# Two experts' weight merges moved from the routing stage into the self-attention ahead of it

**Profiler page.** The page is one execution under the profiler, slowest core; times in us unless marked ns, Lnnn a source line. Parts: engine busy times, 40 slices in busy tenths (PEclk is TensorE's granted clock), DMA queues, the critical chain, the costliest instruction groups (busy, mean ns, idle before and its releaser), DMA issues. The chain is left out here.

```text
span 3045.3 us, 60184 instructions
## 1 busy us (share of the span) xinstructions
PE 2595.1 (85%) x23772; PEld 1537.6 (50%) x23772; DVE 2202.2 (72%) x5675; ACT 1549.1 (51%) x2508; POOL 877.3 (29%) x631
## 2 busy tenths in 40 slices
PE   0398998998898899899899889997999694899997
PEld 0144554555454454455455445554666573465654
DVE  3687877978878788787787877874666633668875
ACT  1565765665666576476576666742333111334342
POOL 1533233333433433324333343311000123413100
PEclk6699999999999999999999999998989697999998
DMA  3234055055044214405505503313310275211100
GB/s 96 59 115 105 9 160 119 2 139 146 1 123 110 54 56 127 105 7 162 119 2 140 141 7 114 104 36 117 116 32 22 73 229 166 76 40 44 49 21 21
DMA packets 154229, 256.00 MB, mean 84 GB/s; under 512 B 26687, under 2 KB 99032, under 8 KB 145368
## 3 DMA queue, kind: packets, MB, share of 16 engines
q1 hardware_dynamic: 150878, 243.77, 28.9%
q0 software_dynamic: 3072, 8.39, 0.8%
HBM read 156.34 MB, written 95.79 MB: 83 GB/s over the span
## 5 line engine op out<-in xcount | busy, mean ns | idle before, releaser
L894 ACT ACTIVATE eb<-bank,small 128x512 f32<-128x512 f32 x512 | 353.1, 690 | 559.9 <-DVE junk L947 557.3
L820 PE MATMUL bank<-kT,qbd 128*32 128x512 f16 x6144 | 431.4, 387 | 55.4 <-ACT eb L894 55.4
L947 DVE TENSOR_SCALAR_CACHE_REDUCE junk<-bank 128x512 f16<-128x512 f32 x512 | 350.8, 685 | 172.4 <-PE bank L820 157.9
L840 PE MATMUL bank<-feat,kron 128*128 128x512 f16 x1536 | 424.2, 386 | 2.0 <-issue 2.0
L956 DVE SCALAR_TENSOR_TENSOR pb<-bank,eb 128x512 f32<-128x512 f32 x512 | 350.5, 685 | 11.5 <-issue 10.0
L961 DVE TENSOR_SCALAR pb<-pb,small 128x512 f32<-128x512 f32 x512 | 322.8, 631 | 18.0
L852 PE MATMUL bank<-ident,pb 128*128 128x128 f32 x2048 | 319.7, 280 | 18.1 <-DVE pb L961 17.8
L852 PEld LDWEIGHTS bank<-ident,pb 128*128 128x128 f32 x2048 | 256.5, 144 | 139.4 <-DVE pb L961 61.0
L906 ACT ACTIVATE ptT<-bank 128x512 f32<-128x512 f32 x512 | 305.6, 597 | 8.0 <-PE bank L852 8.0
L862 PE MATMUL bank<-ptT,vv 128*64 128x64 f32 x8192 | 281.0, 230 | 0.7 <-ACT ptT L906 0.7
L838 PE MATMUL bank<-sepB,sepA 128*128 128x512 f16 x512 | 201.8, 394 | 89.6 <-DVE pb L956 86.4
(11 more groups left out here) (298 smaller groups left out, 4345.5 us busy)
## 6 DMA issues: line engine op xcount, KB each, us to landing
feat_scratch<-stage SPq DMA_DIRECT2D x64, 1024.0 KB, 6.2
feat<-feat_scratch SPq DMA_DIRECT2D x64, 1024.0 KB, 10.9
stage<-in_boxT SPq DMA_DIRECT2D x32, 256.0 KB, 16.4
w1e<-in_w1T SPq DMA_DIRECT2D x8, 1024.0 KB, 6.3
w2e<-in_w SPq DMA_DIRECT2D x8, 1024.0 KB, 9.7
stage<-in_ctxT SPq DMA_DIRECT2D x8, 512.0 KB, 21.8
stage<-in_boxT SPq DMA_DIRECT2D x32, 128.0 KB, 14.2
xin<-in_x SPq DMA_DIRECT2D x8, 512.0 KB, 11.9
```

Of the source, the lines that this page charges most:

```text
L820: last = pe.matmul(Sb[t % 2][32 * i:32 * i + 32, :], qbd[:, g, x, i, j, :], kT[:, y, 4 * g + i, :], start=(x == y), stop=(x == 1))
L840: last = pe.matmul(G, kron[:, x, HT * g:HT * (g + 1), :].rearrange("p h i -> p (h i)"), feat[:, q % SLOTS, j, y, :], start=False, stop=(x ...
L894: act.activation(eb[:, t % 2, :], Sb[t % 2][:, :], ACT.Exp, bias=small[:, t % 2, 3:4], scale=LOWER).then_inc(s["exp"])
L947: dve.tensor_scalar(junk[:, t % 2, :], Sb[t % 2][:, :], -LOWER, None, ALU.mult, ALU.min, accum_out=small[:, t % 2, 3:4]).then_inc(s["top"])
```

**Timings so far.**

| what | value |
|---|---|
| median of 3 runs | 3051.45 us (3051.38 to 3059.16) |
| profiled execution | 3047.11 us, its span 3045.3 us |
| mean granted TensorE clock | 0.935 |
| busy over the span | PE 2595.1 us (85%), DVE 2202.2 (72%), ACT 1549.1 (51%), POOL 877.3 (29%) |
| end of the self-attention (last logits copied) | 2409.3 us |
| routing stage, up to the first instruction of layer 1 | 2410.1 to 2551.4 us |
| 2470 to 2490 us | PE busy 19.32 of 20 us, granted clock 0.93 |

**Reference program.**

```python
def _moe(x, wg, w1, b1, w2, b2):       # E = 8, FF = 1024, D = 256, S = 4096
    gates = jax.nn.softmax(xf @ wg, axis=-1)
    idx = jnp.argmax(gates, axis=-1)
    mask1 = jax.nn.one_hot(idx, E, dtype=x.dtype)
    loc = jnp.sum((jnp.cumsum(mask1, 0) - 1.0) * mask1, -1).astype(jnp.int32)
    keep = loc < cap
    slot = jnp.where(keep, idx.astype(jnp.int32) * cap + loc, E * cap)
    disp = jnp.zeros((E * cap, D), x.dtype).at[slot].set(xf, mode='drop')
    h = jnp.einsum('ecd,edf->ecf', disp, w1) + b1[:, None, :]
    y = (jnp.einsum('ecf,efd->ecd', h, w2) + b2[:, None, :]).reshape(E * cap, D)
    return jnp.where(keep[:, None], gate_val[:, None] * y[jnp.minimum(slot, E * cap - 1)], 0.0)

y1 = _ln(x + _mha(x, in_proj_w, in_proj_b, out_proj_w, out_proj_b), ln1_g, ln1_b)
y2 = _ln(y1 + _moe(y1, wg, w1, b1, w2, b2), ln2_g, ln2_b)
```

**Change tried.**

- Experts 0 and 1 are merged in the self-attention: expert 0's first half at step N = 32 ahead of the transposes of that step, its second half and expert 1's first half behind the work of N = 34. They write the PSUM banks F1 and F0, which the front of the self-attention has left. Expert 1's second half is the first thing that TensorE does in the routing stage.
- VectorE weighs experts 0 and 1 in four portions of four instructions at N = 16 to 19, into the last expert's part of `w12`, which holds nothing else by then.
- The load of expert 2 is issued in the self-attention, ahead of the last four stores of y1; the later loads keep their rule.
- Each bias product stands one merge later: behind merge x comes bias x - 1. Those of experts 0 and 1 stand ahead of merge 2.
- The counts for the slots use banks 1 and 0 alone; the first part of layer 1's products moves from behind merge 1 to behind merge 2, its second part behind merge 3, and the sums of layer 1's eight `wl` parts behind the weighing of expert 2.

```diff
--- before.py
+++ after.py
@@ -1128,6 +1128,9 @@
                 m = Signals(nc, ctx, "w_in late_in blank blanked stored ready x_in0 x_in1 x_in2 x_in3 stat0 aggr0 root0 z zb z_tr "
                             "zT q_mm q_out k_out v_mm v S max exp rec prob p_tr pt pv ov wo_mm r stat1 aggr1 root1 norm y y_tr "
                             "yT lg_mm lg", "m_")
+                r = Signals(nc, mid, "wl_in even_in odd_in step gate_exp hot count_mm wl_sum merge_mm "
+                            "merged b1w w12_mm b12_mm w12_out b12_out send_at sent got_even got_odd got_tr got_ev made_mm made "
+                            "back_even back_odd pair list_tr list list_out list_in back_tr", "r_", m)
                 Se, So, Tp, Op, W0, W1, F0, F1 = bank
                 BQ = COLS.index(("b_in", 0))
@@ -1139,6 +1142,32 @@
                         sp.wait_ge(m["r"], 4 * (j - 3))
                     for t in range(4):
                         sp.dma_start(zz[:, j % 4, t, :], strip(x1_dram, 4 * j + t)).then_inc(m[f"x_in{j % 4}"], 16)
+                def expert_sp(x):
+                    landed = r[("even_in", "odd_in")[x % 2]]
+                    sp.wait_ge(r["b1w"], FF // P * (x - 1))
+                    sp.wait_ge(r["w12_mm"], x - 1)
+                    for dst, src in ((w1e, "w1T"), (w2e, "w2")):
+                        sp.dma_start(dst[x % 2][:, :, :], o(src)[x].rearrange("(k p) d -> p k d", p=P)).then_inc(landed, 16)
+                def merge_pe(out, x, c):
+                    return matmul(out[:, c * D:(c + 1) * D],
+                                  [(w1e[x % 2][:, k, c * P:(c + 1) * P], w2e[x % 2][:, k, :]) for k in range(FF // P)])
+                def weigh_dve(x, w, steps):
+                    for k in steps:
+                        if k == 0:
+                            dve.tensor_scalar(w, w2e[x % 2][:, 0, :], b1c[:, x, 0:1], None, ALU.mult).then_inc(r["b1w"])
+                        else:
+                            dve.wait_ge(r["b1w"], FF // P * x + k)
+                            dve.scalar_tensor_tensor(w, w2e[x % 2][:, k, :], b1c[:, x, k:k + 1], w, ALU.mult,
+                                                     ALU.add).then_inc(r["b1w"])
                 def mha_sp():
                     load_sp(0)
@@ -1168,6 +1197,8 @@
                     for j in range(NB):
                         if j + 4 < NB:
                             load_sp(j + 4)
+                        if j == NB - 1:
+                            expert_sp(2)
                         sp.wait_ge(m["y"], 4 * (j + 1))
                         for u in range(4 * j, 4 * j + 4):
                             sp.dma_start(strip(y1_dram, u), rows[:, u, :]).then_inc(m["stored"], 16)
@@ -1276,7 +1307,14 @@
                     for N in STEPS:
                         if 0 <= N < NTT:
                             scores_pe(N)
+                        if N == NTT:
+                            pe.wait_ge(m["v"], 2 * NB)
+                            pe.wait_ge(m["late_in"], 256)
+                            merge_pe(F1, 0, 0)
                         beside(front_pe, back_pe, N)
+                        if N == NTT + 2:
+                            merge_pe(F1, 0, 1).then_inc(r["w12_mm"])
+                            merge_pe(F0, 1, 0)
                         if 0 <= N - 1 < NTT:
                             turn_pe(N - 1)
                         if 0 <= N - 2 < NTT:
@@ -1424,6 +1462,12 @@
                         if 0 <= N - 1 < NTT:
                             prob_dve(N - 1)
                         beside(front_dve, back_dve, N)
+                        if N == NTT // 2:
+                            dve.wait_ge(m["late_in"], 256)
+                            dve.wait_ge(m["blanked"], 32)
+                        if 0 <= N - NTT // 2 < 4:
+                            x, k = divmod(N - NTT // 2, 2)
+                            weigh_dve(x, w12[:, E - 1, x, :], range(4 * k, 4 * k + 4))
                         if N % 4 == 1 and 0 <= (N + 7) // 4 < NB:
                             first_dve((N + 7) // 4)
                         if 0 <= N - 2 < NTT:
@@ -1475,29 +1519,27 @@
                 got = [wl8[:, 4 * i:4 * i + 2, :, :].rearrange("p h c d -> p (h c) d") for i in range(2)]
                 turned = [wl8[:, 4 * i + 2:4 * i + 4, :, :].rearrange("p h c d -> p h (c d)") for i in range(2)]
                 made = [w1e[i][:, 0:4, :] for i in range(2)]
-                r = Signals(nc, ctx, "wl_in even_in odd_in step gate_exp hot count_mm wl_sum merge_mm "
-                            "merged b1w w12_mm b12_mm w12_out b12_out send_at sent got_even got_odd got_tr got_ev made_mm made "
-                            "back_even back_odd pair list_tr list list_out list_in back_tr", "r_", m)
                 full = [P, NTT, E]
                 flat = "p t e -> p (t e)"
                 BANKS = [(2, 3), (4, 5)]
+                def weighed(x):
+                    return w12[:, E - 1, x, :] if x < 2 else b1w[:, x % 2, :]
                 def routing_sp():
                     for dst, src in ((w_q, "L1q"), (w_k, "L1k"), (w_v, "L1v")):
                         sp.dma_start(dst[:, :, :], o(src).rearrange("(c p) n -> p c n", p=P)).then_inc(r["wl_in"], 16)
                     sp.dma_start(wl8[:, :, :, :], o("wlT").rearrange("(h c p) n -> p h c n", p=P,
                                                                      c=C)).then_inc(r["wl_in"], 16)
-                    for x in range(2, E):
-                        sp.wait_ge(r["b1w"], FF // P * (x - 1))
-                        sp.wait_ge(r["w12_mm"], x - 1)
+                    for x in range(3, E):
                         expert_sp(x)
-                        if x == 3:
+                        if x == 4:
                             sp.wait_ge(r["list"], 1)
                             for w in range(2):
                                 sp.dma_start(list_dram[w].rearrange("b (u s) -> u b s", u=NTT),
                                              listT[w * NTT:(w + 1) * NTT, 0, :].rearrange("u (b s) -> u b s", b=B)
                                              ).then_inc(r["list_out"], 16)
-                        if x == 5:
+                        if x == 6:
                             sp.wait_ge(r["list_out"], 32)
                             sp.dma_start(listT[:, 1, :], list_dram[:, :, :].rearrange("w b (q p) -> (w b q) p", p=P)
                                          ).then_inc(r["list_in"], 16)
@@ -1515,41 +1557,39 @@
                     sp.wait_ge(r["back_even"], 64)
                     sp.wait_ge(r["back_odd"], 64)
-                def expert_sp(x):
-                    landed = r[("even_in", "odd_in")[x % 2]]
-                    for dst, src in ((w1e, "w1T"), (w2e, "w2")):
-                        sp.dma_start(dst[x % 2][:, :, :], o(src)[x].rearrange("(k p) d -> p k d", p=P)).then_inc(landed, 16)
-
                 def back_sp(x):
                     sp.wait_ge(r["made"], C * (x + 1))
                     sp.dma_start(back_dram[x * CAP:(x + 1) * CAP].rearrange("(t p) d -> p t d", p=P),
                                  made[x % 2]).then_inc(r[("back_even", "back_odd")[x % 2]], 16)
                 def routing_pe():
+                    merge_pe(bank[6], 1, 1).then_inc(r["w12_mm"])
                     pe.wait_ge(r["hot"], 1)
-                    for k, by in enumerate((same, less, upto)):
-                        matmul(bank[(1, 6, 0)[k]][:, 0:NTT * E], [(by[:, :], hot[:, :, :].rearrange(flat))]).then_inc(r["count_mm"])
-                    for x in range(E):
-                        i, (wide, bias) = x % 2, BANKS[x % 2]
-                        if x >= 2:
-                            pe.wait_ge(r[("even_in", "odd_in")[i]], 32 * (x // 2))
+                    for out, by in ((bank[1][:, 0:NTT * E], same), (bank[1][:, NTT * E:2 * NTT * E], less),
+                                    (bank[0][:, 0:NTT * E], upto)):
+                        matmul(out, [(by[:, :], hot[:, :, :].rearrange(flat))]).then_inc(r["count_mm"])
+                    bias_pe(0)
+                    bias_pe(1)
+                    for x in range(2, E):
+                        wide = bank[BANKS[x % 2][0]]
+                        pe.wait_ge(r[("even_in", "odd_in")[x % 2]], 32 * (x // 2))
+                        if x >= 4:
                             pe.wait_ge(r["w12_out"], x - 1)
-                            pe.wait_ge(r["b12_out"], x - 1)
                         for c in range(C):
-                            last = matmul(bank[wide][:, c * D:(c + 1) * D],
-                                          [(w1e[i][:, k, c * P:(c + 1) * P], w2e[i][:, k, :]) for k in range(FF // P)])
+                            last = merge_pe(wide, x, c)
                         last.then_inc(r["w12_mm"])
-                        pe.wait_ge(r["b1w"], FF // P * (x + 1))
-                        matmul(bank[bias][:, 0:D], [(ones[:, :], b1w[:, i, :])]).then_inc(r["b12_mm"])
-                        if x == 1:
+                        if x == 2:
```

(72 more changed lines are left out.)

**Outcome.** New time over old: 0.9929, so faster.

The changed kernel takes 3033.61 us (median of 6 runs, 3027.97 to 3044.36); the kernel before took 3055.06 us in the 6 runs beside them. The ratio is 0.9929, 95% interval 0.9908 to 0.9951: faster by 0.7%. The profiled execution's span is 3027.7 us against 3045.3 before, 17.6 us shorter.

What follows compares the result with a forecast made beforehand. The prediction took TensorE to set the pace of the routing stage. Its gains of 24 us less about 5.5 us of costs gave 18.5 us gained, so 3033 us, 8 times in 10 between 3026 and 3042 us.

Steps and rivals of the forecast that it cites:

- TensorE sets the pace of this stage: Routing stage: TensorE's eight merges, not the scatter, were said to hold the first tokens' transposes until 2501.6 us.
- two merges of 8.1 us: Routing stage: one and a half merges leave outright, the remaining half goes into TensorE's wait for the counts; 16.2 us gained.
- the 7.8 us wait for the weighed rows: Routing stage: expert 2's load and both weighings are ready early, so this wait of 7.8 us goes.
- The scatter: Routing stage: the other condition for the transposes; last instruction at 2463.9 us, it would allow them about 28 us sooner.
- forecast: 1: Routing stage: the half merge after the barrier may hold the counts back by 1 us.
- The loads: Routing stage: the loads pace the later merges while the scatter runs beside them; 2 to 3 us more of waits charged.
- the weighing in the middle of the self-attention: Middle of the self-attention: four portions of about 2 us each mostly fit VectorE's slack; 1 us charged.
- the tail of the self-attention: End of the self-attention: moved half merges, about 4 and 8.1 us, fill waits of 4.4 and 8.1 us; 1 us charged.

**Why the forecast time was right, though several of its terms were not.**

**The main cause of the gain: the routing stage loses one and a half merges and most of TensorE's waits.** The forecast said that TensorE sets the pace of this stage, that two merges of 8.1 us go (the half that stays was to fall into TensorE's wait for the counts) and that the 7.8 us wait for the weighed rows goes. The stretch from the start of the stage to the first transposed tokens fell from 91.45 to 64.20 us, by 27.25. From the rows, the merges in it took 61.6 us before (eight) and 49.0 after (six and a half), so 12.6 came from them; TensorE's waits for the counts' input, weighed rows and loads fell by another 13.1 (4.15 + 7.78 + 4.49 to 3.31). The full gain there needs both parts of the change. With the merges put back in the routing stage (and expert 2's load with them, which needs expert 0's buffer) the stretch was 80.2 us, 11.3 less than before, and the kernel took 3051.9 us, ratio 0.999 (0.998 to 1.0): what the stretch gained, the weighing cost in the middle. With the weighing put back instead the stretch was 84.6 us, 6.8 less than before, and the kernel took 3041.86 us, ratio 0.9952, because TensorE then waited 18.2 us for the weighed rows and for the load that they hold back.

**The scatter was not the bound.** Its last instruction started at 2475.4 us, 11.4 us later than before: 9.7 because the stage starts later, 1.7 within it. The half merge ahead of the counts makes them start 2.6 us later against the start of the stage; they then run faster and end 1.1 us later (forecast: 1). TensorE, still merging until 2482, took none of that over. But only just: the tokens' load was issued at 2478.1 and takes 4.4 us (the median of the two), so it landed at about 2482.5, an estimate, and the tokens were transposed at 2484.1. A further cut of the merges would soon meet the scatter.

**The loads cost less than charged.** The forecast added 2 to 3 us of waits for loads started into the scatter. The three waits of the changed kernel are 1.10, 1.55 and 0.66 us, 3.3 in all, against 4.5 before: less, not more. The load of expert 2 ahead of the last stores of the self-attention's output y1 helps here: with it behind them the merge of expert 3 waited 2.56 us and the stretch was 6.5 us longer.

**Failed step: the weighing in the middle of the self-attention was charged with 1 us, on the ground that VectorE had slack; it took 10.5 us.** Four portions of it stood in the steps N = 16 to 19. The forecast took the slack from a mean (VectorE busy 21 of 30 us) and didn't ask which of its steps TensorE waits for. One portion of 2.0 us, ahead of the attention's outputs, made TensorE wait 1.7 us for them. The next, 1.9 us just ahead of the layer norm, made the rows late, and GpSimd's add to `zz` then fell on the last four of their instructions: 3.75 us instead of 1.67. (TensorE's transposes of `zz` release that add; the rows play no part in it.) TensorE waited 3.9 us for the rows instead of 0.2. This was so in three of the four traces with the portions there; in the fourth, added matmuls put off the add, and the four took 1.67 us.

In all, TensorE's waits in the eight steps from N = 16 to 24 grew by 5.7 us. The other 4.8 are longer matmuls: in the 10 us behind the long wait the granted clock was 0.5, half of full speed (1.2 of 2.4 GHz), where it was 1.00 in the kernel before. How much of this part comes from the wait is not settled: the kernel before had a stretch at 0.5 behind a wait of 1.7 us as well, four steps earlier, and with eight more matmuls put into the long wait the eight steps took 73.0 us instead of 76.4, but there GpSimd's add moved too, and the kernel took 3032.77 us, the same within the intervals.

That the place of the portions is the cause of the whole is shown: with the same 16 instructions in the steps N = 16, 20, 24 and 28 the wait for the rows was 0.23 us, the eight steps took 65.7 us instead of 76.4, and the kernel 3021.86 us, ratio 0.9888 (0.9873 to 0.9904), against 0.9929 (0.9908 to 0.9951) of the changed kernel. The 10.7 us between the traces of these steps are the price of the place; between the medians it is 11.8. That GpSimd shares its SBUF interfaces with VectorE, with contention for VectorE's instructions with two SBUF inputs, is stated by the Trainium skill, "GPSIMD Engine Reference", section 1, Specifications; the slowed rows have two (the rows and the bias row), and the trace agrees with 3.75 against 1.67 us.

**Failed step: the tail of the self-attention was charged with 1 us; it gave back 5.9.** The forecast filled idle time with work of the same length and saw no more in it. But the idle TensorE had been running slowly: between 2390 and 2410 us it was busy 10.5 of 20 us at a granted clock of 0.59, and with the merges in its waits 19.3 us at 0.82. Its other work became faster by that: the gate's 16 instructions took 1.95 us instead of 3.58, eight transposes 1.09 instead of 1.97. The tail's last steps have two such sets of transposes, and the gain lies there: from N = 24 to the first set it took 0.4 us more than before, from there to the second 3.8 less, behind it 2.5 less. From N = 24 to the last logits the kernel with the merges put back took 94.1 us, the kernel before 93.4, the changed one 87.5. The Trainium skill, "TensorE: Matmul & The Clock Gate", section "What's actually happening", says that the gate sets the clock by how busy TensorE has been; these rows agree, at both places.

**A cost that wasn't foreseen: 2.3 us between the last logits and the routing stage.** The barrier waits for the stores of y1, the output of the self-attention. Before, the slow tail hid them: the last logits came 6.3 us behind the issue of the last stores and the stage began 0.83 us later. Now they come 3.9 us behind it, and the stage begins 3.12 us later. Having expert 2's load ahead of the stores in the queue makes 1.0 us of it: with the load issued behind them the pause was 2.12 us. That on each DMA engine descriptors are consumed in ring order is stated by the Trainium skill, "DMA: Bandwidth & Descriptors", section "Queues, rings and completion order"; the 1.0 us is what that order cost here.

The sum forecast 18.5 us gained and 3033 us; measured were 21.4 between the medians and 3033.61, and 17.6 between the two traces. By the traces, the forecast undersized the gain of the routing stage by 7 us and missed the tail by 7 in the same direction; the middle was undersized as a cost by 9.5 us, the pause ahead of the routing stage, 2.3 us, was left out, and 2.8 us more were lost ahead of N = 16, where the code is unchanged. So the total was right because the misses nearly cancelled, and that is luck. The kernel before also came out 3.6 us slower in six runs (3055.06) than the 3051.45 us that the forecast started from, which brought the measured time nearer to 3033. The mechanism of the routing stage, TensorE as the engine that ends last, was right because it was read from what ended last there.

**What to carry to other kernels.**

Work moved into an engine's idle time must fit its step, not its mean: look in the timeline for the instruction of that step which another engine waits for, and put the new work behind it or into a step that has none (here 10.5 us against none, with the same instructions). Moving matmuls into TensorE's waits can pay twice, since the work around them runs at the higher clock. And when two pieces of work read one buffer, as the merge and the weighing did here, moving one of them alone leaves most of the gain behind (7 us of 27 with the merges alone): the other still holds back the next load and what waits for its result.

**What the runs showed of the hardware that was not expected.**

- VectorE's four `scalar_tensor_tensor` on 128x256 float32 in SBUF took 3.75 us beside a GpSimd `tensor_tensor` on 128x1024, alone 1.67; the `tensor_tensor` of VectorE on 128x512 took 1.51 beside it, alone 0.69. GpSimd's own add took 2.68 us in the first case and 2.35 in the second. A delay of 1.9 us on VectorE thus became one of 4 us. The whole of it fell on one instruction: of the four, one took 2.56 us and the other three about 0.48 each.
- Filling TensorE's waits at the end of the self-attention raised the granted clock from 2390 to 2410 us from 0.59 to 0.82: one and a half merges were added (4.99 + 7.07 us in the trace), and the stretch from N = 24 to the last logits became 5.9 us shorter.
- An ordinary wait of TensorE of 1.7 us is followed by a stretch at a granted clock of 0.5 in some steps and not in others: in the kernel before behind N = 16 and N = 24 but not N = 20, in the kernel with the weighing in other steps behind N = 20 and N = 24 but not N = 16. Four steps took 31.3 us without such a stretch and 34.4 to 34.5 with one.
